# ScalarE makes the normalised input of the first part in two passes

### What is the reference?

```python
xn = layernorm(x)                      # (x - mean) / sqrt(var + 1e-5), per token
x  = x + linear_attention(xn) + spiking_ffn(xn)          # layer 0: the "first part"
xn = layernorm(x)
x  = x + causal_attention(rmsnorm(xn)) + fp4_ffn(xn)     # layer 1
# causal_attention: 16 heads of 8 channels with rotary positions;
#   scores = q k^T, softmax over the keys, times v, times Wo
# linear_attention: relu, two normalisations and a cube of q and k per head, then q (k^T v)
# spiking_ffn: relu(x W)^2 W', then the number of spikes in 5 steps
```

### What does the change do?

ScalarE gets `norm1`: a first pass of eight operations adds the negated mean to the eight tiles of x, a second pass of eight multiplies them by the inverse root. VectorE's `norm1` is gone, and its statistics stand ahead of the last spike counts; GpSimd's root stands ahead of the splitting of the first rotated half. The shares of the maxima are other numbers.

```diff
-        SHARE = [13, 9, 2, 6, 14, 4, 6, 2, 8, 14, 8, 2]
+        SHARE = [16, 10, 0, 4, 13, 7, 6, 7, 7, 14, 8, 2]
...
-        own_of = [range(OWN + sum([4, 6, 2, 4][:k]), OWN + sum([4, 6, 2, 4][:k + 1])) for k in range(CT)]
+        own_of = [range(OWN + sum([4, 6, 3, 3][:k]), OWN + sum([4, 6, 3, 3][:k + 1])) for k in range(CT)]
...
-        FSHARE = [12, 5, 7, 4, 10, 11, 9, 5]
+        FSHARE = [12, 5, 6, 4, 11, 11, 9, 5]
...
+            def norm1(a):
+
+                act.wait_ge(var1_ready, a + 1)
+                act.wait_ge(xn_turned, 1 + NCH * a)
+                for i in range(TT):
+                    last = av(xn[:, i, :], x_all[:, a * TT + i, :], ACT.Identity, bias=mean1[:, i:i + 1])
+                last.then_inc(x_centred, 1)
+                act.wait_ge(x_centred, a + 1)
+                act.wait_ge(rs1_ready, a + 1)
+                for c in range(NCH):
+                    for i in range(c * CT, (c + 1) * CT):
+                        last = av(xn[:, i, :], xn[:, i, :], ACT.Copy, scale=rs1[:, i:i + 1])
+                    last.then_inc(xn_ready, 1)
+
             def act_batch(a, b, after):
+                if b is None:
+                    norm1(a)
...
                     high_parts(b, 0)
+                    if after is not None:
+                        norm1(after)
                     take_v1(b, 1)
                     high_parts(b, 1)
                 else:
                     setup_fp4()
+                    norm1(after)
...
-                if b is not None:
-                    low_parts(b, 0)
                 if after is not None:
                     root1(after)
+                if b is not None:
+                    low_parts(b, 0)
...
-            def moments(b, mean, var, ve, ready):
+            def moments(b, mean, var, ve, ready, sign=0.5):
...
-                v.tensor_scalar(mean, ms[:, :], 0.5, None, ALU.mult)
+                v.tensor_scalar(mean, ms[:, :], sign, None, ALU.mult)
...
-                moments(a, mean1[:, :], var1, ve1, var1_ready)
-
-            def norm1(a):
-                dve.wait_ge(rs1_ready, a + 1)
-                dve.wait_ge(xn_turned, 1 + NCH * a)
-                for c in range(NCH):
-                    for i in range(c * CT, (c + 1) * CT):
-                        last = v.tensor_scalar(xn[:, i, :], tile_of(a, i), mean1[:, i:i + 1], rs1[:, i:i + 1],
-                                               ALU.subtract, ALU.mult)
-                    last.then_inc(xn_ready, 1)
+                moments(a, mean1[:, :], var1, ve1, var1_ready, -0.5)
...
                 if b is None:
                     moments1(a)
-                    norm1(a)
...
                     norm_k2(a, 1)
+                    if after is not None:
+                        moments1(after)
                     spikes(a, 1)
-                if after is not None:
-                    moments1(after)
...
                     rotate(b, 1)
-                if after is not None:
-                    norm1(after)
```

More of the change, by code:

```diff
@@ L271, in build @@
         rs1_ready = sem("rs1_ready")
+        x_centred = sem("x_centred")
         var2_ready = sem("var2_ready")
@@ L1326, in pool_batch @@
                     norm_x(1)
+                if after is not None:
+                    root1(after)
                 if b is not None:
                     low_parts(b, 0)
-                if after is not None:
-                    root1(after)
                 if b is not None and a is not None:
```

### What does the profiler show before the change?

The page is one execution under the profiler, slowest core; times in us unless marked ns, Lnnn a source line. Parts: engine busy times, 40 slices in busy tenths (PEclk is TensorE's granted clock), DMA queues, the critical chain, the costliest instruction groups (busy, mean ns, idle before and its releaser), DMA issues.

```text
span 899.3 us, 14594 instructions
## 1 busy us (share of the span) xinstructions
PE 770.4 (86%) x4843; PEld 390.2 (43%) x4843; DVE 719.7 (80%) x1732; ACT 503.0 (56%) x1012; POOL 467.8 (52%) x690
## 2 busy tenths in 40 slices
PE   2567858769776779999999999999999999999997
PEld 1346547446453323434444444444344444444354
DVE  5794896995857768898898898988988988989733
ACT  0332423414310435767777777677677777776773
POOL 5312355374273834566556466565665564665532
PEclk9898989969886869999999999999999999999999
DMA  6100013211020142120220220211202202200011
GB/s 198 47 1 1 0 36 77 30 36 36 1 70 1 36 109 32 16 36 2 38 37 2 36 36 4 37 20 19 38 2 37 38 2 36 34 5 2 2 36 59
DMA packets 27081, 28.84 MB, mean 32 GB/s; under 512 B 3072, under 2 KB 20352, under 8 KB 26752
## 3 DMA queue, kind: packets, MB, share of 16 engines
q1 hardware_dynamic: 27008, 27.92, 15.3%
HBM read 18.08 MB, written 8.39 MB: 29 GB/s over the span
## 4 chain that ended last, share of the span: by engine, by line
PE 54%; DVE 32%; ACT 7%; issue 6%; POOL 1%; DMA 0%; ACTq 0%; DVEq 0%; POOLq 0%
PE PC L833 13%; DVE PA L1719 11%; PE PB L808 11%; PE PA L797 10%; ACT area L1207 6%; PE PD L857 3%; PE PD L876 3%; PE PA L670 3%; PE PA L662 3%; DVE area L1608 2%; DVE area L1574 2%; PE PA L624 1%; DVE area L1527 1%; PE PB L644 1%; PE PD L817 1%
## 5 line engine op out<-in xcount | busy, mean ns | idle before, releaser
L1719 DVE CUSTOM_DVE_ANT_0 PA<-PA,strip 128x640 f32<-128x640 f32 (+3 forms) x496 | 368.3, 790 | 71.4 <-PE PA L797 71.0
L1207 ACT ACTIVATE area<-PB 128x512 f32<-128x512 f32 (+1 forms) x512 | 287.5, 588 | 139.8 <-PE PB L808 137.0
L808 PE MATMUL PB<-area 99*128 99x512 bf16 (+3 forms) x768 | 219.6, 333 | 15.1 <-ACT area L1207 2.9
L797 PE MATMUL PA<-area 96*128 96x512 bf16 (+1 forms) x752 | 193.2, 334 | 16.7 <-DVE area L1719 11.3
L833 PE MATMUL PC<-area 128*32 128x512 f32 (+2 forms) x1152 | 128.5, 550 | 0.0
L1412 POOL TENSOR_SCALAR_AFFINE_SELECT area<-area 128x256 f32<-128x256 f32 x160 | 67.6, 427 | 116.8 <-ACT area L1207 115.2
L808 PEld LDWEIGHTS PB<-area 99*128 99x128 bf16 x768 | 64.6, 97 | 146.4 <-ACT area L1207 63.3
L797 PEld LDWEIGHTS PA<-area 96*128 96x128 bf16 x752 | 64.5, 99 | 101.3 <-DVE area L1719 70.9
L1412 POOL TENSOR_SCALAR_AFFINE_SELECT cossin<-cossin 128x512 f32<-128x512 f32 (+1 forms) x64 | 40.5, 633 | 86.1 <-ACT cossin L1207 86.1
L598 PE MATMUL PC<-ident,area 128*128 128x128 f32 x128 | 22.8, 307 | 61.8 <-DVE area L1608 37.6
L1719 DVE DVE_READ_ACCUMULATOR2_ANT area<- 128x1 f32 x512 | 71.8, 140 | 0.1
(11 more groups left out here) (159 smaller groups left out, 1300.3 us busy)
## 6 DMA issues: line engine op xcount, KB each, us to landing
qparts<-area SPq DMA_DIRECT2D x24, 128.0 KB, 2.4
kparts<-area SPq DMA_DIRECT2D x24, 128.0 KB, 2.4
area<-qparts SPq DMA_DIRECT2D x16, 192.0 KB
area<-kparts SPq DMA_DIRECT2D x16, 192.0 KB
x_all<-in SPq DMA_DIRECT2D x4, 512.0 KB, 4.1
area<-qparts SPq DMA_DIRECT2D x16, 128.0 KB
area<-kparts SPq DMA_DIRECT2D x16, 128.0 KB
out<-area SPq DMA_DIRECT2D x8, 256.0 KB, 2.3
```

What stands on the lines that cost most here:

```text
L797: last = mm(max_rows(n, u)[:, s0:s0 + sw], qst[par][0:KA, j, tb * P:(tb + 1) * P], kst[par][0:KA, j, s0:s0 + sw], start=True, stop=True)
L808: last = mm(PB[:, (BEFORE[k] + p) % 2, h * w:(h + 1) * w], kst[par][0:KM, HP[k] * p + h, s * P:(s + 1) * P], qst[par][0:KM, HP[k] * p + h, ...
L1207: av(probs[k % SLOTS][:, hp * p:hp * (p + 1), off:W], PB[:, (BEFORE[k] + p) % 2, 0:hp * w].rearrange("p (h t) -> p h t", h=hp), ACT.Exp).t ...
L1719: v.tensor_tensor_reduce(scores, scores, strip[:, T - w:T], 1.0, -3.4e38, ALU.add, ALU.max, mx[:, tb // CT, tb % CT, j:j + 1]).then_inc(ma ...
```

### What were the times without the change?

| | |
|---|---|
| time, median of 3 runs | 899.96 us (898.51 to 903.14) |
| the profiled execution's own time | 901.05 us |
| span of the profiled execution | 899.3 us |
| busy: PE, DVE, ACT, POOL | 770.4, 719.7, 503.0, 467.8 us |
| 180 to 200 us: PE, DVE, ACT, POOL busy of 20 us | 11.68, 19.61, 4.18, 13.50 us |
| 400 to 700 us: PE, DVE, ACT, POOL busy of 300 us | 290.10, 261.82, 218.72, 175.77 us |

### Did it help?

Run time went down by 3.5%.

The changed kernel takes 868.0 us (865.99 to 872.15, 4 runs) against 899.88 us (898.51 to 903.14, 4 runs); the ratio is 0.9647, 95% interval 0.9601 to 0.9692. The profiled execution took 865.99 us, its span is 864.2 us.

The account below looks back on a forecast made before the run. VectorE was taken to set the pace at the first part's seams, TensorE to be 97% busy in attention. Gains of 4 us at the start, 4 us at each of two seams and 2 us at the first made 14 us, 11 kept: 889 us, 880 to 897.

Parts of the forecast that it names:

- The maxima, counted as nothing: Attention part: with TensorE busy 97% of the time, the new spread of maxima moves a few us either way; counted as nothing.
- groups of maxima that wait on VectorE: Attention part, strongest opposing case: the new spread costs 1 us in each of fourteen head groups, ending near 903 us; slower 0.05.
- 4 us at the start: Before the first batch: ScalarE's first pass hides GpSimd's root, the second ends near 13 us; TensorE starts about 4 us earlier.
- 4 us at each of two seams between batches with a rotation, 2 us at the first: Batch seams: input ready before the rotation ends, reciprocal about 4 us sooner at two; 2 us where no rotation hides the passes.
- Some comes back, 11 of 14 us stay: First part: weights still arriving and delayed GpSimd work can hold the earlier start, so 11 us of 14 us stay.

### Why was the prediction wrong?

The forecast was 889 us, 880 to 897 us. The direction was right, the size was not: the change gained 31.9 us, where 11 us were expected.

The main cause of the measured time is two gains that add up. The normalised input, with the old shares, took the kernel to 881.03 us against 898.74 us, 17.7 us less. The new shares of the maxima, with the old input, took it to 887.5 us against 898.74 us, 11.2 us less.

- **The maxima, counted as nothing.** This step failed outright, and it makes up about half of the 21 us by which the forecast missed. It took TensorE's 97% busy time in the attention part as its limit, and the new spread as noise. With the new lists alone the head groups came every 34.41 us in place of 35.33 us, and these 0.92 us recur in 13 of the 15 intervals between groups. Three maxima of 32 were moved. From the scores of the narrow fourth of twelve steps (one block of 128 queries) to the down projection the old kernel took 6.85 us, with 0.42 us of TensorE idle; the new one takes 5.54 us with none. With only one of the three moved the period was 35.00 us, with the other two 34.88 us: part of it is matmuls taken out of that stretch, part a wait of TensorE for VectorE, which clears altogether only when all three are moved. The page of before had a sign of it:

```profile
L797 PE MATMUL PA<-area 96*128 96x512 bf16 (+1 forms) x752 | 193.2, 334 | 16.7 <-DVE area L1719 11.3
```

TensorE's scores for the maxima stood idle 11.3 us for VectorE's maxima. Of this, 3.9 us are 0.30 us in each of the 13 groups, and the rest lies ahead of the first down projection. The forecast did name groups of maxima that wait on VectorE as the way in which it could fail: 1 us in each group was the right size, with the other sign.

- **4 us at the start.** Right in mechanism and nearly in size: TensorE's first transposition came at 13.55 us in place of 17.03 us, 3.5 us earlier, and a pass of ScalarE took 2.44 us, where 2.3 us were counted. With VectorE making the input and all else new it came at 17.14 us.

- **4 us at each of two seams between batches with a rotation, 2 us at the first.** The mechanism was right, the terms at the later two were too small. From TensorE's first transposition to its second row of transpositions behind the first seam the changed kernel gained 1.7 us, from there to the same row behind the second 6.5 us, and to that behind the third 4.7 us; in three other kernels with this first part it was 0.1 to 2.0, 5.7 to 7.0 and 4.6 to 4.7 us. The forecast counted VectorE's 5.01 us and the wait behind them, and used the moved statistics only to have the mean in time. It left out that the statistics themselves become shorter. In the kernel before they ran beside GpSimd's splitting:

```profile
187.99 2.51 POOL L1286 TENSOR_TENSOR area<-area 128x512 bf16<-128x512 f32 x2
188.06 1.24 DVE L1533 TENSOR_TENSOR area<-area 128x8 f32<-128x8 f32 x1
...
189.42 1.11 DVE L1535 SCALAR_TENSOR_TENSOR area<-area 128x8 f32<-128x8 f32 x1
```

From the first of their records to the last they took 6.2 us there at the third seam, and take 2.8 us now, ahead of the splitting. Some of that is paid back in the spike counts, which now run beside GpSimd; statistics and spike counts together went from 11.9 to 9.4 us at the third seam.

- **Some comes back, 11 of 14 us stay.** The size failed: up to the first scores the profiled execution gained 19.1 us, 3.5 us at the start, 13.0 us over the three seams and 2.6 us behind them. Weights did hold VectorE at the start, for 0.59 us, and one of its operations on them took 1.79 us beside a memset of GpSimd in place of 0.29 us; still TensorE's second row of transpositions came 4.0 us earlier (25.59 us, 29.58 us before). What did come back, the forecast had not named. In the third batch the stretch from that row behind the second seam to VectorE's reciprocal of the key sums ahead of the third took 39.07 us in place of 37.73 us, with TensorE's matmuls busy 33.69 us in place of 32.35 us at a mean granted clock of 0.96 in place of 1.00: from 158.4 to 161.8 us the clock was at its lower level, 1.2 GHz. All six profiled kernels with the new order, the new input or both took 38.97 to 39.07 us there, the kernel before and the one with the new shares alone 37.73 and 37.75 us. Why the clock fell there was not tried.

- **What the forecast didn't see is that the two halves need each other.** With ScalarE making the input but the old order of statistics and root, the kernel gained 3.6 us at the start and, from there to the first scores, nothing (279.70 us, 279.78 us before): ScalarE waited 8.22 us for the mean and then held the values that the next products need. With the new order but VectorE making the input, that distance fell by 6.0 us. With both it fell by 15.6 us, to 264.16 us, and in three other kernels with this first part by 12.3 to 13.4 us; so some 3 us of such a difference can be chance.

One part stays open. Between the first scores and the first down projection the changed kernel took 70.32 us and the one before 74.79 us, but either half of the change alone took about 71 us (71.10 and 71.68 us). So the 4.5 us are not the sum of two parts. They lie in TensorE's matmuls and not in its waits: before, these were busy 62.8 us of that stretch at a mean granted clock of 0.82, in the changed kernel 58.4 us at 0.88, and 12.0 and 11.9 us were left over; with the input alone it was 58.1 us at 0.88, with the shares alone 60.6 us at 0.83. What set the clock there was not tried, and of the kernel before only one execution was profiled.

### What carries over to other kernels?

An operation moved to an idle engine helps only if its inputs are there in time: the new engine works in its own order too, and a late input holds all that stands behind it. Move the producer first, then the operation, and look at what the new engine has to do next.

A busy share of 97% does not make the order within a repeated group noise. Look in one period for the place where the nearly full engine still waits, and which of its work stands ahead of the last product; here moving three maxima of 32 was worth 0.92 us in nearly every period.

### What did the runs show of the hardware?

Beside work of GpSimd some of VectorE's operations take much longer. With the statistics in their old place, beside the splitting, those of 8 columns with two tensor inputs took up to 1.24 us (others 1.13, 1.11, 0.57 and 0.16 us), those with one tensor input 0.16 to 0.17 us; ahead of the splitting all take 0.16 to 0.17 us. The long ones end just behind an operation of GpSimd: at 187.94 us in the kernel before, where GpSimd's ended at 187.92 us, and at 190.53 us, where it ended at 190.50 us. So their length depends on when they start. Beside GpSimd's memsets of 2048 columns, one VectorE operation on 128 columns, with a median of 0.34 us, took 3.54 us in the kernel before and 7.03 us in the one with the new shares alone, which is the length of the four memsets (7.04 us); it ended at 18.39 us, the last of the four at 18.31 us. On ScalarE the second pass over the same input took 2.45 us beside the same memsets, where the first, mostly ahead of them, took 2.44 us. The Trainium skill, "GPSIMD Engine Reference", section "1. Specifications", states that the two engines share SBUF interfaces, with contention for VectorE instructions in a 2-port perf mode or with two SBUF inputs; the first numbers agree with the second of these kinds. That the long operation runs in the first kind no run here shows.

TensorE's rows at the seam go with its granted clock. In the kernel before, TensorE stood idle for 7.57 us ahead of the third seam's four transpositions; the clock was at its lower level (0.50) when they ran, and they took 1.09 us. In the changed kernel, with no idle time in front, it was at its upper level (1.00), and they took 0.60 us.
